# Three homes for the inner halves of an expert tile, and its second layer placed behind the first layer of the tile after next

## The chip, the core and the metric

The kernel runs on one core of one Trainium2 chip. The time is that of one execution on the device, in microseconds. The core has five engines that run side by side, each through its own list of instructions in the order written, and that wait for each other at semaphores: TensorE (PE, with its weight loads shown apart as PEld), VectorE (DVE), ScalarE (ACT), GpSimd (POOL) and SyncE (SP, which here only starts transfers).

## What is computed

Four sequences of 512 tokens with 128 features go through an alignment (a dynamic time warping against 77 context rows, with its way traced back) whose result is added to `x`, and then through a mixture of experts. The change touches the experts alone:

```python
scores = sigmoid(xf @ gate_w + bias)                 # 2048 tokens, 8 experts
top_scores, top_idx = top_k(scores, 2)               # each token goes to 2 experts
up = einsum('th,ehi->tei', xf, up_w) + up_b          # 128 -> 512
hact = gelu(up)
eo = einsum('tei,eih->teh', hact, down_w) + down_b   # 512 -> 128
combined = einsum('teh,te->th', eo * 0.1, w)
shared = (gelu(xf @ sw_up + sb_up) @ sw_down + sb_down) * 0.1
out = shared + combined                              # then scaled by its peak, and x is added
```

## The kernel before

All five instruction lists are written by hand; no scheduler moves anything. After the routing GpSimd scatters the tokens' rows, sorted by expert, into a DRAM buffer (L618). Meanwhile TensorE does the shared layer (`shared`, L944). Then comes the expert stage: 23 tiles (`EXPERT_TILES`) of 256 rows, each wholly of one expert, in a pipeline over all engines. Products are made in f16 halves: a value is split into a high and a low half, and each product is three matmuls (`three_passes`, L917 to L919).

For tile j the steps are these, in the order in which the data goes through them:

- SP loads its rows into `x_row` (`load`, L509), two homes; it waits until tile j - 2 is turned and GpSimd has kept its places.
- GpSimd copies weights and target places out of the rows (`keep_place`, L626, L627).
- TensorE turns the rows (`turn`, L958, two transposes).
- ScalarE writes the high half (`x_high`, L765), DVE the low one (`x_low`, L1280), which signals `xT_ready`.
- TensorE does the first layer (`up`, 12 matmuls of 256 columns, two signals `up_done`). The weights' address is computed from a register with the tile's expert.
- ScalarE applies Gelu (`gelu`, L773, four instructions) into `hid`; DVE splits that into `hid_hi` (L1286) and `hid_lo` (L1288) (`hid_halves`, signals `hid_ready`).
- TensorE does the second layer (`down`, 24 matmuls of 128 columns, one signal `y_done`); its wait for `hid_ready` stands at an address instruction of TensorE's list.
- ScalarE scales the result into one of four rows `y_row` (`y_copy`, L782), which waits until the scatter of tile j - 4 out of the same row has landed.
- GpSimd scatters it to `expert_dram` (L640, two indirect DMAs).

`hid`, `hid_hi` and `hid_lo` have two homes each (`SLOTS`, L61). TensorE's loop (L992) does, in step j, `down`(j - 2), `up`(j), `turn`(j + 2); ScalarE's loop (L790) `y_copy`(j - 2), `gelu`(j), `x_high`(j + 2); DVE's loop (L1294) `hid_halves`(j), `x_low`(j + 2). GpSimd's loop (L633) does `keep_place`(j + 4) and then the two scatters of tile j. `down` writes one of two PSUM banks (`Y_BANKS`), so `down`(j) overwrites what `y_copy`(j - 2) has read.

When all scatters have landed, SP and ScalarE read `expert_dram` back token by token, TensorE adds it up (L1008), and the result is scaled and written out.

Of the kernel before, what the change touches and what calls it, by code (L numbers as in the profile page):

```python
# [23 lines left out]
F16 = mybir.dt.float16  # L24
# [3 lines left out]
ACT = mybir.ActivationFunctionType  # L28
# [32 lines left out]
SLOTS = 2  # L61
Y_SLOTS = 4
HALVES = 2
ET = 2 * P
PARTS = ET // P
TILES_EACH = B * S // ET
# [5 lines left out]
def build(nc, x, ctx_in, gate_w, gate_b, up_w, up_b, down_w, down_b, sw_up, sb_up, sw_down, sb_down, out):  # L72
    with ExitStack() as stack:
# [143 lines left out]

        x_flat = x_sb[:].rearrange("p n d -> p (n d)")
        result, at = within(x_flat, 0, (B, TPB, H))
        hid, at = within(arena_f, 0, (SLOTS, HALVES, I * PARTS // HALVES))  # L220
        hid_hi, at = within(arena_d, TILES * H, (SLOTS, HALVES, I * PARTS // HALVES), F16)
        shared_hi = [within(arena_b, b * NCH * S // 2, (NCH, S), F16)[0] for b in range(B - 1)]
        shared_hi.append(within(arena_f, 2 * B * S, (NCH, S), F16)[0])
        y_row, at = within(arena_d, at, (Y_SLOTS, PARTS, H))
        xT_hi, at = within(arena_d, at, (SLOTS, ET), F16)
        S_LAST = at
        xT_lo, at = within(arena_a, TILES * P, (SLOTS, ET), F16)
        hid_lo, at = within(arena_g, 0, (SLOTS, HALVES, I * PARTS // HALVES), F16)
        shared_g, at = within(arena_g, at, (2, S))
        shared_lo = []  # L230
        for b in range(B - 1):
            half, at = within(arena_g, at, (NCH, S), F16)
            shared_lo.append(half)
        shared_lo.append(within(arena_d, S_LAST, (NCH, S), F16)[0])
        x_row, at = within(arena_g, at, (SLOTS, PARTS, H + 2))
        row_and_place2, at = within(arena_c, 0, (TILES, H + 2))
        weight = row_and_place[:, :, H + 1], row_and_place2[:, :, H + 1]
        padding = sb("padding", [P, H + 2])
# [409 lines left out]
        def _(act):  # L648
# [118 lines left out]
            def gelu(j, k):  # L767
                for m in range(HALVES):
                    act.wait_ge(up_done, j * HALVES + (m + 1))
                    for q in range(NCH // HALVES):  # L770
                        cols = slice(q * ET, (q + 1) * ET)
                        bias = tile_bias[:, j:j + 1, m * (NCH // HALVES) + q]
                        last = act.activation(hid[:, k, m, cols], banks[UP_BANK + HALVES * k + m][:, cols], ACT.Gelu,  # L773
                                              bias=bias, scale=1.0 / WSCALE)
                    last.then_inc(gelu_done, 1)

# [13 lines left out]
            for j in range(EXPERT_TILES + SLOTS):  # L790
                if j == EXPERT_TILES - 1:
                    act.wait_ge(place_kept, EXPERT_TILES)
                if j >= SLOTS:
                    y_copy(j - SLOTS)
                if j < EXPERT_TILES:
                    gelu(j, j % SLOTS)
                if j + SLOTS < EXPERT_TILES:
                    x_high(j + SLOTS, j % SLOTS)

# [12 lines left out]
        def _(pe):  # L812
# [103 lines left out]
            def three_passes(o, a_hi, a_lo, b_hi, b_lo, start, stop):  # L916
                pe.matmul(o, a_hi, b_hi, start=start, stop=False)  # L917
                pe.matmul(o, a_hi, b_lo, start=False, stop=False)  # L918
                return pe.matmul(o, a_lo, b_hi, start=False, stop=stop)  # L919
# [29 lines left out]
                    if b >= 2:  # L949
                        shared_down(b - 2)  # L950

            expert_reg = [pe.alloc_register(f"expert{k}") for k in range(SLOTS)]

            def turn(j, k):

# [4 lines left out]

            def up(j, k):

                pe.reg_load(expert_reg[k], tile_expert[0:1, j:j + 1])
                e = pe.snap(expert_reg[k], min_val=0, max_val=E - 1)
                pe.wait_ge(xT_ready, j + 1)
                for m in range(HALVES):
                    for q in range(NCH // HALVES):
                        c = m * (NCH // HALVES) + q
                        o = banks[UP_BANK + HALVES * k + m][:, q * ET:(q + 1) * ET]
                        w = bass.ds(e * I + c * P, P)  # L970
                        mm = three_passes(o, up_hi[:, w], up_lo[:, w], xT_hi[:, k, :], xT_lo[:, k, :], True, True)
                    mm.then_inc(up_done, 1)

            def down(j, k):

                e = pe.snap(expert_reg[k], min_val=0, max_val=E - 1)
                pe.wait_ge(hid_ready, j * HALVES + HALVES)
                for n in range(PARTS):
                    for c in range(NCH):
                        w = bass.ds(e * I + c * P, P)  # L980
                        m, q = c // (NCH // HALVES), c % (NCH // HALVES)
                        h = slice(q * ET + n * P, q * ET + (n + 1) * P)
                        mm = three_passes(banks[Y_BANKS[k]][:, n * H:(n + 1) * H], hid_hi[:, k, m, h], hid_lo[:, k, m, h],
                                          down_hi[:, w], down_lo[:, w], c == 0, c == NCH - 1)
                mm.then_inc(y_done, 1)

# [3 lines left out]
            for j in range(SLOTS):  # L990
                turn(j, j)
            for j in range(EXPERT_TILES + SLOTS):  # L992
                if j >= SLOTS:
                    down(j - SLOTS, j % SLOTS)
                if j < EXPERT_TILES:
                    up(j, j % SLOTS)
                if j + SLOTS < EXPERT_TILES:
                    turn(j + SLOTS, j % SLOTS)

            pe.wait_ge(gelu_done, EXPERT_TILES * HALVES)  # L1000
            for b in range(B):
# [12 lines left out]
        def _(dve):  # L1014
# [277 lines left out]
            for j in range(SLOTS):  # L1292
                x_low(j, j)
            for j in range(EXPERT_TILES):  # L1294
                hid_halves(j, j % SLOTS)
                if j + SLOTS < EXPERT_TILES:
                    x_low(j + SLOTS, j % SLOTS)

# [41 lines left out]
```

## Time and profile before

| | |
|---|---|
| three runs | 296.72, 302.98, 307.83 us (median 302.98) |
| profiled execution | 298.46 us, of which the traced span is 296.8 |
| TensorE busy | 181.3 us (61%) |
| VectorE busy | 189.4 us (64%) |
| ScalarE busy | 128.9 us (43%) |
| GpSimd busy | 108.5 us (37%) |
| expert stage | about 187.7 to 279.2 us of the span |
| granted TensorE clock | 0.811 of full speed over the span, 1.00 from 205 to 258 us |

Busy is the time in which an engine executes; register, branch, semaphore and DMA-issuing instructions don't count. In the rows, "idle before" is the time in which the engine did nothing ahead of an instruction, and "<-" names what ended it, as far as the profile tells; "issue" means that nothing it shows was waited for, "remote" that the releaser is unknown to it. Matmuls are pipelined: one of 128 columns is listed with 0.22 us, but the next starts 0.06 us after it. Shares over the whole span are means over stages with different limits.

### The profile page before, as it was taken

What the parts mean: (1) busy time and instruction counts of PE and PEld (TensorE: products, weight loads), DVE (VectorE), ACT (ScalarE), POOL (GpSimd) and SP (SyncE); (2) the same over time, 40 slices, a digit from 0 to 9 for tenths busy, and PEclk for the clock granted to TensorE, in tenths of its full rate; (3) what the DMA queues carried; (4) which work ended last, traced back from release to release, by engine and by line L of the source; (5) the groups of instructions that cost most, each with busy time, mean ns of one, the idle gap of its engine ahead of it and who ended that gap; (6) DMA issues with size and microseconds to landing.
All of it is one profiled execution on the core that took longest, in us unless ns stands there. A gap on an engine that the chain in (4) does not pass through costs nothing.

```text
span 296.8 us, 5194 instructions
## 1 busy us (share of the span) xinstructions
PE 181.3 (61%) x1302; PEld 116.5 (39%) x1303; DVE 189.4 (64%) x915; ACT 128.9 (43%) x334; POOL 108.5 (37%) x201
## 2 busy tenths in 40 slices
PE   1690089990000026650877990698899898895972
PEld 0340034430000015540322330487788787784730
DVE  3843999999927726848198640286667758773035
ACT  5450049940003050681464400457657657663023
POOL 8100030000000040110777776136677668685200
PEclk9998559998555555555589996699999999999897
DMA  6003999994230000000111111222222222100184
GB/s 196 0 20 91 136 304 326 214 158 68 55 62 3 1 2 2 1 0 0 46 47 45 53 45 54 72 65 75 66 75 73 73 71 72 63 14 3 26 257 141
DMA packets 39747, 22.83 MB, mean 77 GB/s; under 512 B 14796, under 2 KB 36787, under 8 KB 39719
## 3 DMA queue, kind: packets, MB, share of 16 engines
q1 hardware_dynamic: 34712, 16.93, 25.2%
q0 software_dynamic: 2496, 4.24, 4.4%
q10 hardware_dynamic: 2511, 1.33, 1.6%
q8 instruction: 12, 0.20, 0.3%
q14 instruction: 16, 0.13, 0.2%
HBM read 12.51 MB, written 10.89 MB: 79 GB/s over the span
## 4 chain that ended last, share of the span: by engine, by line
issue 37%; DVE 26%; PE 17%; ACT 7%; DMA 7%; another core or an unknown queue 4%; POOL 1%; SPq 0%; POOLq 0%; ACTq 0%; DVEq 0%
DVE arena_b L1071 7%; DVE edge L1062 4%; PE bank L919 4%; ACT arena_f L773 3%; DVE arena_g L1288 3%; PE bank L917 3%; DVE arena_f L1066 3%; PE bank L918 3%; DVE arena_c L1063 3%; PE bank L1008 2%; DVE arena_d L1286 2%; DVE arena_f L1073 2%; ACT arena_d L782 2%; PE bank L828 2%
## 5 line engine op out<-in xcount | busy, mean ns | idle before, releaser
L640 POOL DMA_INDIRECT expert_dram<-arena_d,result_place x46 | 48.9, 1063 | 27.3 <-ACT arena_d L782 18.9
L917 PE MATMUL bank<-down_hi,arena_d 128*128 x184 | 34.9, 222 | 10.2 <-DVE arena_g L1288 9.6
L773 ACT ACTIVATE arena_f<-bank,tile_bias 128x256 f32<-128x256 f32 x92 | 37.0, 498 | 2.8 <-PE bank L919 2.7
L1286 DVE CAST arena_d<-arena_f 128x512 f16<-128x512 f32 x46 | 20.2, 439 | 23.0 <-ACT arena_f L773 17.8
L918 PE MATMUL bank<-down_lo,arena_d 128*128 x184 | 34.0, 219 | 0.5 <-issue 0.5
L919 PE MATMUL bank<-down_hi,arena_g 128*128 x184 | 34.0, 220 | 0.5 <-issue 0.5
L1288 DVE TENSOR_TENSOR arena_g<-arena_f,arena_d 128x512 f16<-128x512 f32 x46 | 32.5, 707 | 1.6
L918 PE MATMUL bank<-arena_a,up_hi 128*128 128x256 f16 (+1 forms) x108 | 32.3, 299 | 0.0
L864 PE MATMUL bank<-arena_b,minus_one 128*128 (+1 forms) x26 | 3.9, 185 | 42.7 <-issue 42.7
L599 POOL COPY met_at<-arena_b 32x3 f16 (+1 forms) x26 | 3.9, 181 | 67.7 <-DVE arena_b L1131 63.5
L1071 DVE TENSOR_TENSOR_SCAN arena_b<-arena_c,edge,arena_a 64x33 f32<-64x33 f32 x92 | 25.6, 278 | 4.6 <-DMA arena_a<-dist_dram 4.6
L782 ACT ACTIVATE arena_d<-bank,result_weight 128x128 f32<-128x128 f32 x46 | 14.7, 379 | 29.1 <-PE bank L919 15.7
L917 PE MATMUL bank<-arena_d,up_hi 128*128 128x256 f16 x92 | 25.5, 277 | 0.7 <-DVE arena_a L1280 0.7
L919 PE MATMUL bank<-arena_d,up_lo 128*128 128x256 f16 x92 | 25.4, 276 | 0.0
L618 POOL DMA_INDIRECT sorted_dram<-row_and_place,slot x16 | 17.6, 1098 | 15.4 <-DVE slot L1246 10.8
L917 PEld LDWEIGHTS bank<-down_hi,arena_d 128*128 128x128 f16 x184 | 17.9, 97 | 13.0 <-issue 12.3
L864 PEld LDWEIGHTS bank<-arena_b,minus_one 128*128 128x128 f16 x26 | 2.7, 104 | 44.6 <-issue 44.4
L1280 DVE TENSOR_TENSOR arena_a<-bank,arena_d 128x256 f16<-128x256 f32 x23 | 9.5, 414 | 14.8 <-ACT arena_d L765 14.8
L919 PEld LDWEIGHTS bank<-down_hi,arena_g 128*128 128x128 f16 x184 | 18.0, 98 | 1.5 <-issue 1.5
L918 PEld LDWEIGHTS bank<-down_lo,arena_d 128*128 128x128 f16 x184 | 17.9, 98 | 1.2 <-issue 0.5
L618 POOL DMA_INDIRECT sorted_dram<-arena_c,slot x16 | 16.4, 1023 | 4.9 <-issue 4.9
L1066 DVE TENSOR_TENSOR arena_f<-arena_b,arena_c 64x32 f16<-64x32 f32 x91 | 16.1, 177 | 0.0
(235 smaller groups left out, 460.0 us busy)
## 6 DMA issues: line engine op xcount, KB each, us to landing
sorted_dram<-padding SPq DMA_DIRECT2D x1, 2990.0 KB, 20.8
arena_g<-sorted_dram SPq DMA_DIRECT2D x23, 130.0 KB
arena_d<-in_L_ffn_up_w SPq DMA_DIRECT2D x6, 256.0 KB, 5.3
arena_d<-in_L_ffn_down_w SPq DMA_DIRECT2D x5, 256.0 KB, 5.8
x_sb<-in_x SPq DMA_DIRECT2D x4, 256.0 KB, 4.5
arena_b<-expert_dram SPq DMA_DIRECT2D x4, 256.0 KB, 5.5
arena_c<-expert_dram ACTq DMA_DIRECT2D x4, 256.0 KB, 6.1
out<-x_sb SPq DMA_DIRECT2D x4, 256.0 KB, 2.3
```

Source lines behind the costliest of these rows:

```text
L618: pool.indirect_dma_start(out=sorted_dram.ap(), in_=src[:, t, :], in_offset=None, out_offset=bass.IndirectOffsetOnAxis(ap=slot[:, k * TILE ...
L640: pool.indirect_dma_start(out=expert_dram.ap(), in_=y_row[:, j % Y_SLOTS, n, :], in_offset=None, out_offset=bass.IndirectOffsetOnAxis(ap=p ...
L773: last = act.activation(hid[:, k, m, cols], banks[UP_BANK + HALVES * k + m][:, cols], ACT.Gelu, bias=bias, scale=1.0 / WSCALE)
L782: last = act.activation(y_row[:, j % Y_SLOTS, n], banks[Y_BANKS[j % SLOTS]][:, n * H:(n + 1) * H], ACT.Copy, scale=result_weight[:, j * PA ...
L917: pe.matmul(o, a_hi, b_hi, start=start, stop=False)
L918: pe.matmul(o, a_hi, b_lo, start=False, stop=False)
L919: return pe.matmul(o, a_lo, b_hi, start=False, stop=stop)
L1062: dve.stream_shuffle(edge[:, s % 2:s % 2 + 1], cost[:, s, W:W + 1], to_right).then_inc(inputs_ready, 1)
L1066: dve.tensor_tensor(goes_left[:, s - 1], cost[:, s, 0:W], best[:, s - 1, 1:W + 1], ALU.is_lt).then_inc(compared, 1)
L1071: dve.tensor_tensor_scan(cost[:, s + 1, :], best[:, s, :], dsk[:, s, :], edge[:, s % 2:s % 2 + 1], ALU.min, ALU.add).then_inc(cost_ready, 1)
L1286: dve.tensor_copy(hid_hi[:, k, m, :], hid[:, k, m, :]).then_inc(hid_hi_ready, 1)
L1288: dve.tensor_tensor(hid_lo[:, k, m, :], hid[:, k, m, :], hid_hi[:, k, m, :], ALU.subtract).then_inc(hid_ready, 1)
```

## The change

The inner values `hid`, `hid_hi`, `hid_lo` get three homes each, used in turn by j mod 3, and TensorE's expert register likewise. Room for that is made by moving `x_row` from one arena to another. In TensorE's loop `down`(j - 2) moves from ahead of `up`(j) to behind `turn`(j + 2); in ScalarE's loop `gelu`(j) moves ahead of `y_copy`(j - 2). The last two `down`s get a wait for `y_row_ready`, since for them no later `x_high` stands between.

```diff
+HID_SLOTS = 3
-        hid, at = within(arena_f, 0, (SLOTS, HALVES, I * PARTS // HALVES))
-        hid_hi, at = within(arena_d, TILES * H, (SLOTS, HALVES, I * PARTS // HALVES), F16)
+        hid, at = within(arena_f, 0, (HID_SLOTS, HALVES, I * PARTS // HALVES))
+        hid_hi, at = within(arena_d, TILES * H, (HID_SLOTS, HALVES, I * PARTS // HALVES), F16)
...
-        hid_lo, at = within(arena_g, 0, (SLOTS, HALVES, I * PARTS // HALVES), F16)
+        x_row, at = within(arena_a, at, (SLOTS, PARTS, H + 2))
+        hid_lo, at = within(arena_g, 0, (HID_SLOTS, HALVES, I * PARTS // HALVES), F16)
...
-        x_row, at = within(arena_g, at, (SLOTS, PARTS, H + 2))
...
             for j in range(EXPERT_TILES + SLOTS):
                 if j == EXPERT_TILES - 1:
                     act.wait_ge(place_kept, EXPERT_TILES)
+                if j < EXPERT_TILES:
+                    gelu(j, j % SLOTS)
                 if j >= SLOTS:
                     y_copy(j - SLOTS)
-                if j < EXPERT_TILES:
-                    gelu(j, j % SLOTS)
                 if j + SLOTS < EXPERT_TILES:
                     x_high(j + SLOTS, j % SLOTS)
...
             def down(j, k):
-                e = pe.snap(expert_reg[k], min_val=0, max_val=E - 1)
+                i = j % HID_SLOTS
+                if j >= EXPERT_TILES - SLOTS:
+                    pe.wait_ge(y_row_ready, j - SLOTS + 1)
+                e = pe.snap(expert_reg[i], min_val=0, max_val=E - 1)
                 pe.wait_ge(hid_ready, j * HALVES + HALVES)
...
             for j in range(EXPERT_TILES + SLOTS):
-                if j >= SLOTS:
-                    down(j - SLOTS, j % SLOTS)
                 if j < EXPERT_TILES:
                     up(j, j % SLOTS)
                 if j + SLOTS < EXPERT_TILES:
                     turn(j + SLOTS, j % SLOTS)
+                if j >= SLOTS:
+                    down(j - SLOTS, j % SLOTS)
...
             for j in range(EXPERT_TILES):
-                hid_halves(j, j % SLOTS)
+                hid_halves(j, j % HID_SLOTS)
                 if j + SLOTS < EXPERT_TILES:
                     x_low(j + SLOTS, j % SLOTS)
```

TensorE at the point where its loop reaches step 2, before. The transposes into bank 7 are `turn`(3), bank 5 takes `down`(0); the matmuls with `up_lo` ahead of them end `up`(1).

```order
L919 MATMUL bank3<-arena_d,up_lo 128x256
L958 MATMUL bank7<-ident,arena_g 128x128 [waits x_row_in1]
L958 MATMUL bank7<-ident,arena_g 128x128
L917 ISA [waits hid_ready]
L917 MATMUL bank5<-down_hi,arena_d 128x128
L918 REGISTER_ALU
L918 MATMUL bank5<-down_lo,arena_d 128x128
```

The same point in the changed kernel, whose line numbers are one higher; bank 0 takes `up`(2).

```order
L920 MATMUL bank3<-arena_d,up_lo 128x256
L959 MATMUL bank7<-ident,arena_a 128x128 [waits x_row_in1]
L959 MATMUL bank7<-ident,arena_a 128x128
L964 TENSOR_LOAD tile_expert
L918 ISA [waits xT_ready]
L918 MATMUL bank0<-arena_d,up_hi 128x256
L919 MATMUL bank0<-arena_a,up_hi 128x256
```

Behind `turn`(3) now stands the load of the expert's number and the wait for `xT_ready` of tile 2; `down`(0) with its wait for `hid_ready` comes after `up`(2) and `turn`(4).

ScalarE in the middle of its loop, before: L782 is `y_copy`, L773 `gelu`, L765 `x_high`.

```order
L765 ACTIVATE arena_d<-bank4 128x256 [waits xT_in_psum]
L782 ACTIVATE arena_d<-bank6,result_weight 128x128 [waits y_done]
L782 ACTIVATE arena_d<-bank6,result_weight 128x128
L773 ACTIVATE arena_f<-bank2,tile_bias 128x256 [waits up_done]
L773 ACTIVATE arena_f<-bank2,tile_bias 128x256
L773 ACTIVATE arena_f<-bank3,tile_bias 128x256 [waits up_done]
L773 ACTIVATE arena_f<-bank3,tile_bias 128x256
L765 ACTIVATE arena_d<-bank7 128x256 [waits xT_in_psum]
```

The same step in the changed kernel (lines one higher).

```order
L766 ACTIVATE arena_d<-bank4 128x256 [waits xT_in_psum]
L774 ACTIVATE arena_f<-bank2,tile_bias 128x256 [waits up_done]
L774 ACTIVATE arena_f<-bank2,tile_bias 128x256
L774 ACTIVATE arena_f<-bank3,tile_bias 128x256 [waits up_done]
L774 ACTIVATE arena_f<-bank3,tile_bias 128x256
L783 ACTIVATE arena_d<-bank6,result_weight 128x128 [waits y_done]
L783 ACTIVATE arena_d<-bank6,result_weight 128x128
L766 ACTIVATE arena_d<-bank7 128x256 [waits xT_in_psum]
```

`y_copy` with its wait for `y_done` has moved behind `gelu`; `x_high` stays last in the step, now right behind `y_copy`.

## Rows read from the trace of the kernel before

**Rows 1.** Groups by line, 186 to 279.3 us: busy us, mean ns | idle before.

```profile
L640 POOL DMA_INDIRECT expert_dram<-arena_d,result_place x46 | 48.9, 1063 | 27.3 <-ACT arena_d L782 18.9 <-issue 8.4
...
L917 PE MATMUL bank<-down_hi,arena_d 128*128 x184 | 34.9, 222 | 10.2 <-DVE arena_g L1288 9.6 <-issue 0.5
```

**Rows 2.** Busy us (count) of PE, PEld, DVE, ACT, POOL by stretch; first, last of five.

```profile
205.19:215.89 10.70, 9.36 (x116) 8.40 (x115) 7.56 (x16) 6.96 (x21) 7.61 (x13) 1.00 0.23 66
...
247.97:258.68 10.71, 9.41 (x117) 8.42 (x116) 7.55 (x16) 7.07 (x21) 7.61 (x12) 1.00 0.25 76
```

**Rows 3.** Timeline of GpSimd in one stretch: start us, us, what [idle before].

```profile
212.67 1.21 POOL L640 DMA_INDIRECT expert_dram<-arena_d,result_place  x1 [1.86 <-ACT arena_d L782]
...
215.89 1.26 POOL L640 DMA_INDIRECT expert_dram<-arena_d,result_place  x1 [0.16 <-issue]
...
218.92 0.98 POOL L640 DMA_INDIRECT expert_dram<-arena_d,result_place  x1 [0.16 <-issue]
...
221.31 0.20 POOL L627 CAST result_place<-arena_g 128x2 uint32<-128x2 f32 x1
223.37 1.21 POOL L640 DMA_INDIRECT expert_dram<-arena_d,result_place  x1 [1.86 <-ACT arena_d L782]
```

**Rows 4.** Timeline of TensorE: `down`(4), `up`(6), `turn`(8); ends of later `down`s.

```profile
207.52 0.22 PE L917 MATMUL bank<-down_hi,arena_d 128*128 x1
...
208.81 0.22 PE L919 MATMUL bank<-down_hi,arena_g 128*128 x1
208.86 0.27 PE L917 MATMUL bank<-arena_d,up_hi 128*128 128x256 f16 x1
...
210.39 0.22 PE L917 MATMUL bank<-down_hi,arena_d 128*128 x1
...
215.04 0.23 PE L917 MATMUL bank<-down_hi,arena_d 128*128 x1 [1.28 <-DVE arena_g L1288]
...
219.50 0.22 PE L919 MATMUL bank<-down_hi,arena_g 128*128 x1
```

**Rows 5.** Timeline of ScalarE: `y_copy`(4), `gelu`(6), `x_high`(8), `y_copy` of tiles 6, 7.

```profile
211.21 0.62 ACT L782 ACTIVATE arena_d<-bank,result_weight 128x128 f32<-128x128 f32 x2 [2.33 <-remote]
211.72 1.57 ACT L773 ACTIVATE arena_f<-bank,tile_bias 128x256 f32<-128x256 f32 x4
213.15 0.42 ACT L765 ACTIVATE arena_d<-bank 128x256 f16<-128x256 f32 x1
...
217.22 0.62 ACT L782 ACTIVATE arena_d<-bank,result_weight 128x128 f32<-128x128 f32 x2 [1.41 <-PE bank L919]
...
221.91 0.62 ACT L782 ACTIVATE arena_d<-bank,result_weight 128x128 f32<-128x128 f32 x2 [2.01 <-remote]
```

**Rows 6.** Waits: who waited for whom, us in total, times, longest; 186 to 279.3 us.

```profile
ACT arena_d L782 <- remote: 10.4, 5, 2.3
```

**Rows 7.** Timeline, all engines: end of the shared layer.

```profile
177.74 0.38 PE L919 MATMUL bank<-arena_f,down_lo 128*128 128x512 f16 x1
...
183.20 0.97 POOL L618 DMA_INDIRECT sorted_dram<-arena_c,slot  x1 [0.30 <-issue]
...
186.39 0.60 ACT L749 ACTIVATE arena_d<-bank 128x512 f32<-128x512 f32 x1 [6.47 <-remote]
```

**Rows 8.** Timeline of DVE, then GpSimd: `x_low`(2) and the second tile's scatter.

```profile
194.01 0.41 DVE L1280 TENSOR_TENSOR arena_a<-bank,arena_d 128x256 f16<-128x256 f32 x1
...
201.97 1.21 POOL L640 DMA_INDIRECT expert_dram<-arena_d,result_place  x1 [1.60 <-ACT arena_d L782]
```

**Rows 9.** Timeline of GpSimd: the last scatters.

```profile
269.36 1.21 POOL L640 DMA_INDIRECT expert_dram<-arena_d,result_place  x1 [2.31 <-ACT arena_d L782]
...
275.74 0.98 POOL L640 DMA_INDIRECT expert_dram<-arena_d,result_place  x1 [1.32 <-issue]
```

**Rows 10.** Timeline of DVE: starts of the high halves of tile 6.

```profile
212.60 0.43 DVE L1286 CAST arena_d<-arena_f 128x512 f16<-128x512 f32 x1 [2.03 <-ACT arena_f L773]
...
213.67 0.46 DVE L1286 CAST arena_d<-arena_f 128x512 f16<-128x512 f32 x1
```

More of the change, by code:

```diff
@@ L772, in gelu @@
                         bias = tile_bias[:, j:j + 1, m * (NCH // HALVES) + q]
-                        last = act.activation(hid[:, k, m, cols], banks[UP_BANK + HALVES * k + m][:, cols], ACT.Gelu,
+                        last = act.activation(hid[:, j % HID_SLOTS, m, cols], banks[UP_BANK + HALVES * k + m][:, cols], ACT.Gelu,
                                               bias=bias, scale=1.0 / WSCALE)
@@ L950, in shared @@
                         shared_down(b - 2)
-            expert_reg = [pe.alloc_register(f"expert{k}") for k in range(SLOTS)]
+            expert_reg = [pe.alloc_register(f"expert{k}") for k in range(HID_SLOTS)]
             def turn(j, k):
@@ L961, in up @@
             def up(j, k):
-                pe.reg_load(expert_reg[k], tile_expert[0:1, j:j + 1])
-                e = pe.snap(expert_reg[k], min_val=0, max_val=E - 1)
+                pe.reg_load(expert_reg[j % HID_SLOTS], tile_expert[0:1, j:j + 1])
+                e = pe.snap(expert_reg[j % HID_SLOTS], min_val=0, max_val=E - 1)
                 pe.wait_ge(xT_ready, j + 1)
@@ L974, in down @@
             def down(j, k):
-                e = pe.snap(expert_reg[k], min_val=0, max_val=E - 1)
+                i = j % HID_SLOTS
+                if j >= EXPERT_TILES - SLOTS:
+                    pe.wait_ge(y_row_ready, j - SLOTS + 1)
+                e = pe.snap(expert_reg[i], min_val=0, max_val=E - 1)
                 pe.wait_ge(hid_ready, j * HALVES + HALVES)
@@ L982, in down @@
                         h = slice(q * ET + n * P, q * ET + (n + 1) * P)
-                        mm = three_passes(banks[Y_BANKS[k]][:, n * H:(n + 1) * H], hid_hi[:, k, m, h], hid_lo[:, k, m, h],
+                        mm = three_passes(banks[Y_BANKS[k]][:, n * H:(n + 1) * H], hid_hi[:, i, m, h], hid_lo[:, i, m, h],
                                           down_hi[:, w], down_lo[:, w], c == 0, c == NCH - 1)
```

## The prediction

> **What bounds the kernel now.** I read three views of the expert stage, from the first expert matmul to the last scatter. The groups by line give the bait: the first matmul of `down` waits 9.6 us for DVE L1288, the inner halves [rows 1]. The busy time by stretch shows that the stage repeats: five stretches of three tiles each take 10.7 us [rows 2]. The timeline of one such stretch, engine by engine, then tells who paces it.
>
> On GpSimd the stretch is one unbroken run of scatters and `keep_place`: tile 4 from 212.67, tile 5 from 215.89, tile 6 from 218.92, the last copy over at 221.51. Then it stands idle 1.86 us until the scatter of tile 7 at 223.37 [rows 3]. So 8.84 us of work and 1.86 us of idleness make the 10.70.
>
> On TensorE one tile is `down` 1.34 us (207.52 to 208.86), `up` and `turn` together 1.53 us (to 210.39) [rows 4]: 2.87 us, 8.61 for three tiles. It has 2.09 us to spare in every stretch, and the 1.28 us for which it waits at 215.04 for the halves [rows 4] come out of that.
>
> What ends GpSimd's idleness is `y_copy` (L782), and `y_copy` itself waits for TensorE's signal. That signal is late. The last matmul of `down`(4) begins at 208.81 and takes 0.22 us; ScalarE, waiting for it alone, starts at 211.21, 2.18 us after. For `down`(7) the same: 219.50 plus 0.22, and ScalarE starts at 221.91 after 2.01 us idle [rows 4, 5]. There are five such waits, 10.4 us [rows 6]; the view names no releaser for them. In the shared layer the last matmul ends at 178.12, nothing but scatters runs until 184.17, and ScalarE starts at 186.39 [rows 7]. In each case the signal comes when a long run of scatters is over (221.51, then 221.91). Why, no row says; I take it as found: **a signal that falls due late in a run of scatters is held until the run ends.** Signals due earlier in a run get through: `y_copy`(6) starts at 217.22, 4.55 us into it, and there the view does name the matmul that released it [rows 5]. The hold costs 1.86 us of GpSimd each time: 0.40 until the signal, 0.62 for `y_copy`, 0.84 until the scatter starts.
>
> GpSimd's idle times add up to 14.5 us: 1.60 before tile 1, five of 1.86, 2.31 before tile 20, 1.32 before tile 22 [rows 3, 8, 9]. What the change can win must be found among them; TensorE's 9.6 us are another account.
>
> **The change, part by part.** The sum is made against the profiled execution, 298.46 us (span 296.8). The three runs shown have a median of 302.98; the four executions together have their middle at 300.7, and I carry the sum's difference over to that.
>
> *The first tiles.* `down`(0) no longer stands ahead of `up`(2) and `turn`(4) but behind them. It waits now for halves that are written when DVE turns to x_low(2) at 194.01; `up`(2) will wait for x_low(2) itself, 0.41 us more [rows 8]. Then `up`(2) and `turn`(4) take 1.53 us. So y_done(0), and with it the first scatter, comes 1.5 to 1.9 us later; a `down` right after its wait starts slowly (the instructions that compute its addresses wait with it), which one that finds its halves ready need not. I take **+1.4 us**, bounds 1.2 and 1.9. GpSimd does not make this up by itself.
>
> *The middle.* Take the moment R at which a held signal arrives (211.2 now). Behind it ScalarE will have `y_copy`(4), 0.51 to the next start, x_high(8) 0.42, then `gelu`(7) 1.57 and `y_copy`(5) [rows 5]. x_low(8) is written at R + 1.4, `up`(8) with `turn`(10) runs to R + 3.0, `down`(6) to R + 4.4. x_low(9) stands on DVE behind the halves of tile 7, two of 1.07 us [rows 10] after the first part of a `gelu` that starts at R + 0.8, so it is written at R + 4.3; `up`(9) with `turn`(11) runs to R + 6.0, `down`(7) to R + 7.35. Now `down`(7) ends at 219.72, R + 8.5. The new order thus makes y_done(7) due 1.15 us earlier, 5.9 us into the run (which starts at R + 1.47) instead of 7.05. That is just ahead of the scatter that now holds it (218.92). I expect it to slip through: runs of four tiles, held at the fifth. From tile 1 to the end there are then five holds (before tiles 5, 9, 13, 17, 21) instead of five, 2.31 and 1.32: 9.3 against 12.9 us, **-3.6 us**. Bounds: -1.3 if runs stay at three tiles and only the last stall goes, since `gelu`(22) now stands ahead of `y_copy`(20) and `down`(22) no longer waits for its halves; -14.5 if no signal is held.
>
> *The waits.* `down`(21) and `down`(22) wait for `y_copy`(19) and `y_copy`(20), ahead of bank reuse. Queued behind are only the last sums of TensorE, for which by_token must land first. Cover: `up`(22) and two `down`s, 4.0 us, against 0.62 of `y_copy`; without cover 0.6 us on the path. I count nothing, and up to 0.6. x_high(j + 2) and with it DVE's x_low now stand behind `y_copy`(j - 2), thus behind the signal of `down`(j - 2); the walk above has that in it. The third home, the moved x_row and the third register issue nothing: the count of matmuls, activations, casts and DMAs is the same.
>
> Sum: +1.4 - 3.6 = **-2.2 us**, 296.3 for the profiled execution; at the middle of the executions 298.5.
>
> *A rule against my reading.* TensorE is busy 9.4 of 10.70 us and its weight loads 8.4, GpSimd 7.6 [rows 2]; by these shares TensorE is the fullest. The Trainium skill (Perfetto Trace Analysis, Identifying the Most-Contended Engine) says to work on the engine with the highest occupancy, and for TensorE to go by the share of weight loads; by it the 9.6 us of TensorE's waits would come back, 288.9 for the profiled execution. But GpSimd's run lasts 8.84 us in each stretch [rows 3] although 7.6 are counted as busy; what lies between two scatters counts as idle. So I keep to the timeline and let the rule stand as the first rival.
>
> **The rivals.** (1) *TensorE paces, or nothing is held any more:* all 14.5 us of GpSimd's idleness go, less the late start: -13.1, 287.6 us. For it: the shares above; against it: TensorE's spare 2.09 us in each stretch. (2) *Slower: the hold strikes earlier.* y_done(j - 2) will stand behind `up`(j) and `turn`(j + 2), 1.53 us later against its own halves. If the signal of a run's third tile falls due after about 6 us and is held, runs shrink to two tiles: 3.22 for the first, 3.03 less the 0.16 ahead of the next scatter for the second, 1.86 idle, 3.98 us a tile against 3.57, over 18 tiles +7.4, with start and end +7.5: 308.2. It decides where a run's third tile is not scattered right behind its second. Against it: in the walk y_done(6) is due at R + 4.4. (3) *Scatters stretch.* They take 1.21 to 1.26 us beside DVE's casts and 0.98 otherwise [rows 3]; the mean is 1.063 [rows 1]. If DVE's work, no longer in gaps, lies beside all 46, that is +9.1 us; half of it +4.5, 305. The Trainium skill (Advanced Engine Details and Errata, VectorE Performance Modes) says that VectorE's second port is shared with GpSimd and that the two block each other; the rows agree. (4) *Nothing moves:* runs stay at three tiles, +1.4 - 1.3: 300.8. (5) Longer runs, of five or six: two holds fewer, 295.
>
> **Chances.** Runs of four 0.32, (4) 0.27, (5) 0.10, (1) 0.13, (2) 0.12, (3) 0.06. The forecast is the likeliest, 298.5. A run of this kernel differs from the next by about 2%, and less than that, some 6 us, a measurement cannot tell from no change. Over 2% faster are (1) and a good part of (5), with the long end of the first: 0.23; over 2% slower (2) and half of (3), with some for what I did not see: 0.17; within 2%: 0.60. The range 289 to 309 takes in the first case, (2), (3) at half, (4) and (5); it leaves out (1) and the far end of (3). The likeliest case alone has 296 to 302.
>
> **What would show it.** Right: in the new profile TensorE's wait for DVE L1288 nearly gone, a wait at `up` for x_low in its place, GpSimd's first scatter 1.2 to 1.9 us later, and GpSimd idle about 1.9 us once in four tiles. The walk is wrong if the stretch between two idle times still has three tiles, or two. The reading that GpSimd paces is wrong if tiles are scattered closer than 2.75 us apart (tile 6 with its 0.16) or if GpSimd idles for a signal that came promptly. The held signals are misread if `y_copy` waits 2 us while no scatter runs.

## The result and the profile after

The changed kernel takes 301.45 us in the median (300.16 to 312.99, ten runs) against 297.23 us (296.24 to 307.83, ten runs): a ratio of 1.0137, 95% interval 1.0087 to 1.0186. It is 1.4% or 4.1 us slower, less than the 2% that count as a difference, but clearly so. The forecast was 298.5 us and 0.7% faster. The profiled execution of the changed kernel took 313.34 us; it starts its first expert matmul at 199.78 us of its span, 12.1 later than before (187.69), since signals of the shared layer came late in it (ScalarE waited 9.9 us for one of them). So I compare it with before stage by stage.

The first fence has the groups by line of the expert stage of the changed kernel, 199 to 291 us. Its lines stand one to four higher than before: L640 is L641, L782 is L783, L917 is L918, L1280 is L1284, L1008 is L1012.

```profile
L641 POOL DMA_INDIRECT expert_dram<-arena_d,result_place x46 | 47.7, 1036 | 31.7 <-ACT arena_d L783 22.4 <-issue 9.3
...
L918 PE MATMUL bank<-down_hi,arena_d 128*128 x184 | 33.7, 220 | 1.8 <-ACT arena_d L783 1.2 <-issue 0.6
...
L918 PE MATMUL bank<-arena_d,up_hi 128*128 128x256 f16 x92 | 25.3, 274 | 4.0 <-DVE arena_a L1284 3.9
```

Against [rows 1], TensorE's 9.6 us of waiting for the inner halves at `down` are gone, and 3.9 us for x_low at `up` have come. That is what the change set out to do. But GpSimd now waits 22.4 us for `y_copy`, where it waited 18.9.

Next the stretch from one idle time of GpSimd to the next (columns as in [rows 2]), and GpSimd's own timeline in it.

```profile
222.03:229.36 7.33, 6.44 (x76) 5.51 (x76) 5.10 (x10) 4.60 (x15) 4.83 (x9) 1.00 0.21 61
```

```profile
222.03 0.98 POOL L641 DMA_INDIRECT expert_dram<-arena_d,result_place  x1 [1.75 <-ACT arena_d L783]
223.31 0.98 POOL L641 DMA_INDIRECT expert_dram<-arena_d,result_place  x1 [0.30 <-issue]
...
224.81 1.20 POOL L641 DMA_INDIRECT expert_dram<-arena_d,result_place  x1 [0.16 <-issue]
226.32 0.99 POOL L641 DMA_INDIRECT expert_dram<-arena_d,result_place  x1 [0.30 <-issue]
227.29 0.21 POOL L627 COPY result_weight<-arena_a 128x2 f32<-128x2 f32 x1
227.42 0.21 POOL L628 CAST result_place<-arena_a 128x2 uint32<-128x2 f32 x1
229.36 0.98 POOL L641 DMA_INDIRECT expert_dram<-arena_d,result_place  x1 [1.74 <-ACT arena_d L783]
```

In [rows 3] three tiles stood between two idle times; here there are two. 5.60 us of work (222.03 to 227.63) and 1.74 of idleness make 7.33, 3.67 us a tile against 3.57. The idle time is the same kind as before, only more frequent. Why it comes, TensorE's and ScalarE's timelines show (two engines, one fence each), with the row of the waits for the whole stage.

```profile
224.88 0.22 PE L920 MATMUL bank<-down_hi,arena_g 128*128 x1
224.97 0.28 PE L918 MATMUL bank<-arena_d,up_hi 128*128 128x256 f16 x1
...
226.18 0.27 PE L920 MATMUL bank<-arena_d,up_lo 128*128 128x256 f16 x1
227.08 0.44 PE L959 MATMUL bank<-ident,arena_a 128*128 128x128 f32 x2 [0.63 <-DMA arena_a<-sorted_dram]
```

```profile
223.53 1.64 ACT L774 ACTIVATE arena_f<-bank,tile_bias 128x256 f32<-128x256 f32 x4
227.90 0.62 ACT L783 ACTIVATE arena_d<-bank,result_weight 128x128 f32<-128x128 f32 x2 [2.73 <-remote]
228.41 0.38 ACT L766 ACTIVATE arena_d<-bank 128x256 f16<-128x256 f32 x1
```

```profile
ACT arena_d L783 <- remote: 24.7, 9, 2.8
```

The last matmul of a `down` starts at 224.88 and ends at 225.10; `y_copy`, for which ScalarE waits alone since 225.17, starts at 227.90, just after GpSimd's last copy (227.63). The signal was held 2.8 us. There are nine such waits, 24.7 us, against five and 10.4 [rows 6]. And x_high (228.41) now stands behind that `y_copy`, so x_low and the next `up` wait for the held signal too.

The second place is the end. First the changed kernel's last matmuls, then those of before, then the granted clock while the last sums run (before, then after).

```profile
291.06 1.05 PE L1008 MATMUL bank<-ident,arena_d 128*128 128x128 f32 x8
296.44 2.08 PE L1012 MATMUL bank<-arena_b,ident 128*128 128x512 f32 x2 [4.33 <-DMA arena_c<-expert_dram]
298.31 1.91 PE L1012 MATMUL bank<-arena_c,ident 128*128 128x512 f32 x2
300.02 1.56 PE L1012 MATMUL bank<-arena_b,ident 128*128 128x512 f32 x2
301.42 1.02 PE L1012 MATMUL bank<-arena_c,ident 128*128 128x512 f32 x2
```

```profile
281.30 1.05 PE L1004 MATMUL bank<-ident,arena_d 128*128 128x128 f32 x8
283.85 1.12 PE L1008 MATMUL bank<-arena_b,ident 128*128 128x512 f32 x2 [1.49 <-DMA arena_c<-expert_dram]
284.81 1.02 PE L1008 MATMUL bank<-arena_c,ident 128*128 128x512 f32 x2
```

```profile
283.80:286.00 2.20, 2.15 (x5) 1.05 (x6) 0.13 (x1) 0.00 (x0) 0.00 (x0) 1.00 1.15 346
```

```profile
296.40:298.50 2.10, 2.06 (x3) 1.03 (x4) 0.00 (x0) 0.00 (x0) 0.00 (x0) 0.50 1.15 345
```

TensorE now has the shared layer's sums done at 292.11, stands idle for 4.33 us, and meets the last sums at granted clock 0.50, its lower level of 1.2 GHz: 9.45 us for them in the chain that ended last, where before they took 7.15 after 1.49 us of idleness at clock 1.00.

```profile
296.44 9.45 PE bank L1012 x16
```

```profile
283.85 7.15 PE bank L1008 x16
```

### The profile page after: what moved, and what is told of

Read it like the earlier page. It is cut to its first block, busy times and chain, and to the rows that moved or that the text cites. A ratio compares the mean times of both kernels' runs of the same rounds, so it can differ in the third digit from the quotient of the medians.

```text
span 311.6 us, 5195 instructions
## 1 busy us (share of the span) xinstructions
PE 185.3 (59%) x1302; PEld 115.0 (37%) x1303; DVE 189.7 (61%) x915; ACT 127.7 (41%) x334; POOL 105.0 (34%) x201
## 4 chain that ended last, share of the span: by engine, by line
DVE 27%; PE 21%; ACT 19%; another core or an unknown queue 14%; issue 10%; DMA 6%; DVEq 1%; ACTq 0%; SPq 0%
ACT arena_f L774 7%; DVE arena_b L1075 6%; PE bank L920 4%; DVE edge L1066 4%; PE bank L918 4%; ACT arena_d L783 3%; PE bank L919 3%; PE bank L1012 3%; DVE arena_f L1070 3%; DVE arena_c L1067 3%; ACT row_and_place L730 2%; DVE arena_f L1077 2%; PE bank L938 1%; ACT arena_d L766 1%
## 5 line engine op out<-in xcount | busy, mean ns | idle before, releaser
L641 POOL DMA_INDIRECT expert_dram<-arena_d,result_place x46 | 47.7, 1036 | 31.7 <-ACT arena_d L783 22.4
L918 PE MATMUL bank<-down_hi,arena_d 128*128 x184 | 33.7, 220 | 1.8 <-ACT arena_d L783 1.2
L920 PE MATMUL bank<-down_hi,arena_g 128*128 x184 | 33.2, 219 | 2.1 <-issue 2.0
L918 PE MATMUL bank<-arena_d,up_hi 128*128 128x256 f16 x92 | 25.3, 274 | 4.0 <-DVE arena_a L1284 3.9
L783 ACT ACTIVATE arena_d<-bank,result_weight 128x128 f32<-128x128 f32 x46 | 14.8, 386 | 31.2 <-remote 24.7
L1284 DVE TENSOR_TENSOR arena_a<-bank,arena_d 128x256 f16<-128x256 f32 x23 | 9.5, 419 | 24.7 <-ACT arena_d L766 24.7
L619 POOL DMA_INDIRECT sorted_dram<-row_and_place,slot x16 | 16.6, 1036 | 15.4 <-DVE slot L1250 10.8
L918 PE MATMUL bank<-arena_a,up_hi 128*128 128x512 f16 x16 | 7.6, 472 | 21.4 <-ACT arena_g L757 20.2
L918 PEld LDWEIGHTS bank<-down_hi,arena_d 128*128 128x128 f16 x184 | 17.9, 97 | 4.9 <-issue 4.4
L757 ACT ACTIVATE arena_g<-bank,up_bias 128x512 f32<-128x512 f32 x16 | 10.8, 686 | 17.9 <-remote 10.7
```

The costliest lines, as they stand in the source:

```text
L619: pool.indirect_dma_start(out=sorted_dram.ap(), in_=src[:, t, :], in_offset=None, out_offset=bass.IndirectOffsetOnAxis(ap=slot[:, k * TILE ...
L641: pool.indirect_dma_start(out=expert_dram.ap(), in_=y_row[:, j % Y_SLOTS, n, :], in_offset=None, out_offset=bass.IndirectOffsetOnAxis(ap=p ...
L757: act.activation(shared_g[:, n % 2, :], banks[S_UP_BANKS[n % 2]][:], ACT.Gelu, bias=up_bias[:, E, n % NCH:n % NCH + 1], scale=1.0 / WSCALE ...
L783: last = act.activation(y_row[:, j % Y_SLOTS, n], banks[Y_BANKS[j % SLOTS]][:, n * H:(n + 1) * H], ACT.Copy, scale=result_weight[:, j * PA ...
```

## The experiments

Two theories were to be told apart. **H**: TensorE's signals are held while GpSimd scatters, and the new order has them fall due where they are held. **C**: TensorE's clock at the end. Their rivals stand with each run. "Stage" is the time from the first `turn` to the start of the last scatter, "tail" from there to the end of the span, all in us, read from the starts in each profile.

| kernel | first turn to first scatter | first to last scatter | stage | tail |
|---|---|---|---|---|
| before | 9.96 | 79.37 | 89.3 | 19.7 |
| before, second profile (e5) | 9.08 | 77.76 | 86.8 | 19.2 |
| changed | 10.62 | 79.59 | 90.2 | 21.7 |
| changed, second profile (e1) | 10.55 | 81.52 | 92.1 | 20.9 |
| e2, homes only | 9.08 | 82.43 | 91.5 | 19.1 |
| e3, ScalarE's order back | 11.28 | 90.77 | 102.1 | 21.1 |
| e4, TensorE's order back | 11.20 | 94.68 | 105.9 | 19.2 |
| e6, sums later | 10.56 | 79.58 | 90.1 | 19.5 |
| e12, idle matmuls | 10.55 | 79.91 | 90.5 | 19.4 |
| e7, x_high first, sums later | 10.62 | 76.63 | 87.3 | 20.6 |
| e9, keep_place between scatters, waited for | 10.56 | 82.32 | 92.9 | 19.2 |
| e10, the same in before | 9.09 | 78.19 | 87.3 | 19.6 |
| e11, e9 with x_high first | 10.55 | 85.81 | 96.4 | 19.7 |
| e13, e9 without the wait | 10.56 | 83.17 | 93.7 | 21.1 |
| e14, e9 in every second tile | 10.56 | 86.53 | 97.1 | 21.3 |
| e15, e13 in before | 9.09 | 80.91 | 90.0 | 19.3 |
| e16, e14 in before | 9.08 | 77.86 | 86.9 | 19.5 |
| e17, wait ahead of a tile | 10.56 | 80.75 | 91.3 | 19.5 |
| e18, e17 with x_high first | 11.69 | 79.78 | 91.5 | 20.7 |

The means of the two profiles each make the stage 3.1 us longer (91.1 against 88.1) and the tail 1.8 (21.3 against 19.5), together 4.9; the timed difference is 4.1. So both places count, and the account closes to within what one profile differs from the next; that what lies ahead of the first turn cost both kernels alike in the timed runs is assumed, not shown. Each run from e2 on stands here with one profile, while the two profiles of one kernel differ by 2.5 and 1.9 us in the stage. Where no ratio is given below, the times of a run were too spread for one by what lies ahead of the first turn, and I read the stage.

**e1 and e5, both kernels again.** No edit.

> The changed kernel as it is, once more, so that its expert stage can be read in an execution whose early stages take as long as those of before. Theory H (held signals, two-tile runs): GpSimd idles 1.75 us once in two tiles, 7.35 us a stretch, from the second or third tile to the end; 300 to 303 us. Rival S (the first profile of the changed kernel was disturbed in the expert stage too, and the 1.4 % come from the start and the last tiles): runs of three or four tiles between idle times, 10.7 us or more a stretch.

> The kernel before as it is, on the same chip as the next three, for its stages. Theory H: stretches of three tiles, 10.7 us; first turn to last scatter 89.3 us; last scatter to end 19.7 us with the last sums (L1008) at 7.15 us. What differs from run to run lies ahead of the first turn, where the shared layer's signals wait for the end of the scatters into sorted_dram: 3.5 us between the last of these and the first turn in the profile of before, 18 in that of after. Rival M (chips differ in the expert stage too): other pitches than 10.7.

e1 fell into two-tile stretches from tile 1 on, 7.45 us each, with eleven held waits of `y_copy`, 32.3 us: H, not S. e5 had stretches of three tiles again (4.41 + 3.22 + 3.03 = 10.66 us), but in its second half also longer runs, and a shorter stage. So the number of tiles in a run is not fixed by the order alone in the kernel before; in the changed one, in e6 and in e12 it was two from tile 1 to tile 18.

**e2, e3, e4: the parts of the change apart.** e2 has neither new order; in e3 ScalarE's loop, in e4 TensorE's is put back:

```diff
 e3, ScalarE
-    gelu(j)
     y_copy(j - SLOTS)
+    gelu(j)
     x_high(j + SLOTS)
 e4, TensorE
+    down(j - SLOTS)
     up(j)
     turn(j + SLOTS)
-    down(j - SLOTS)
```

> Only the three homes, the third register and x_row's new place; both orders, TensorE's and ScalarE's, as before. Theory H: as before, 297 us (ratio 0.997 to 1.003), stretches of three tiles. Rival M (the new places in SBUF cost time, by what scatters and casts share): 300 us or more, scatters longer than 1063 ns in the mean.

> ScalarE's order as before (y_copy, gelu, x_high), all else changed: TensorE runs down(j-2) behind up(j) and turn(j+2). So gelu(j) waits for down(j-2) too. Theory H (TensorE's order sets at which scatter of a run its signals fall due): stretches of two tiles stay, 300 to 304 us. Rival A (it is y_copy standing behind the four activations of gelu, 1.5 us): back to three tiles and 297 us.

> TensorE's order as before (down(j-2), up(j), turn(j+2)), all else changed: ScalarE runs gelu(j) ahead of y_copy(j-2), and every down waits for the y_copy of the tile two before, which has emptied its bank. Theory H: stretches of three tiles come back, 296 to 299 us. Rival A: slower than before, 300 to 304 us, y_copy 1.5 us later in each tile.

e2 ran in stretches of three for its first twelve tiles (4.54 + 3.24 + 3.04 = 10.82 us) and then in shorter ones; its stage of 91.5 is not that of before, though its scatters are no longer (1056 ns in the mean) and its tail is as before. So H's "as before" missed, and rival M is not excluded: on the same chip the changed kernel's stage was 92.1. How much of the longer stage is the orders' and how much comes with the homes stays open. e3 and e4 both missed by far. With one order alone the stage takes 102 and 106 us, 11 and 15 more than the changed kernel's mean of 91.1. In e4 every `down` also waits for the `y_copy` of two tiles before, so it is not the order alone that differs. Below, ScalarE in e4: it runs tiles in pairs and then waits 4.2 us at `gelu` for a held signal of `up`, whose last matmul ended at 245.35, with nothing else to do.

```profile
243.04 0.48 ACT L766 ACTIVATE arena_d<-bank 128x256 f16<-128x256 f32 x1
247.72 1.57 ACT L774 ACTIVATE arena_f<-bank,tile_bias 128x256 f32<-128x256 f32 x4 [4.20 <-remote]
```

So neither H's "TensorE's order sets it" nor A's "ScalarE's order sets it" is right alone: the two orders have to match, and which signal of TensorE the hold strikes, `y_done` or `up_done`, depends on both.

**e6 and e12: the tail.**

```diff
 e6
+            pe.wait_ge(y_row_ready, EXPERT_TILES)      # ahead of the shared layer's sums
 e12
+            for k in range(4):                         # behind them
+                pe.matmul(banks[XT_BANKS[0]][:], ident[:], accT[:, 0:S], start=True, stop=True)
```

> The changed kernel, with TensorE's sums of the shared layer (L1006, L1008) made to wait for the last y_copy. Theory C (the tail of the changed kernel lost 2 us because TensorE had its sums done 4.3 us ahead of the landing rows, idled, and ran the last sums L1012 at granted clock 0.5): TensorE idles 2 us instead of 4.3 to 5.1, the last sums take 7.2 us instead of 8.7 to 9.5, and the time falls by about 2 us, ratio to before 1.005 to 1.01. Rival W (the tail is longer because the last scatters land later): the last sums as long as before the edit, no gain, or a loss of some us if the sums now end after the landing.

> The changed kernel with the four idle matmuls of TensorE alone, behind the sums of the shared layer. Theory C (TensorE's granted clock falls to 0.5 because it stands idle 4.3 to 5.1 us before the last sums): TensorE idles 1 to 2 us there, L1012's sums take 7.2 us instead of 8.7 to 9.5, 2 us less than the changed kernel. Rival W: the sums keep their length, or are late by what the idle matmuls take.

Theory C holds in both. The rows are the first of the last sums in e6, then in e12, then e6's granted clock.

```profile
289.93 1.12 PE L1013 MATMUL bank<-arena_b,ident 128*128 128x512 f32 x2 [0.53 <-DMA arena_c<-expert_dram]
```

```profile
298.81 1.12 PE L1014 MATMUL bank<-arena_b,ident 128*128 128x512 f32 x2 [0.88 <-DMA arena_c<-expert_dram]
```

```profile
289.90:292.00 2.10, 2.07 (x5) 1.05 (x6) 0.05 (x1) 0.00 (x0) 0.00 (x0) 1.00 1.15 346
```

With the idle time cut to 0.53 and 0.88 us the clock is 1.00 in both, the last sums take 7.15 and 7.22 us, and the tail is 19.5 and 19.4, as before. As time, e6 measured a ratio of 1.0119 (1.0024 to 1.0214) to before: it agrees with a gain of 1.5 to 2 us, which that interval is too wide to show.

**e8: GpSimd busy, but no scatters.** Each scatter becomes four copies of its rows into a scratch tile.

> The changed kernel with each scatter of the expert stage replaced by four copies on GpSimd of the same 128 x 128 rows into a scratch tile (no result rows reach memory; expert_dram is cleared early by one transfer): GpSimd as busy as before, but it makes no descriptors. Theory H in the form that scatters hold TensorE's signals: no wait of y_copy on an unnamed releaser in the expert stage, signals at once, tiles 2.9 to 3.3 us apart. Rival G (any unbroken work of GpSimd holds them): waits of 2 us and more stay.

```profile
L789 ACT ACTIVATE arena_d<-bank,result_weight 128x128 f32<-128x128 f32 x46 | 14.3, 367 | 39.1 <-PE bank L927 39.1
```

All waits of `y_copy` now end with a matmul that the view names, none with an unnamed releaser; each `y_copy` that waited started 0.03 to 0.05 us after the end of the last matmul. So GpSimd's being busy does not by itself hold them. But in this run each copy waits at a semaphore for the copy before it; whether the scatters themselves hold the signals, or their following one another without such a stop, is not separated here. The second half of the expectation failed: tiles did not come 2.9 to 3.3 us apart, since x_row was freed late and `turn` waited 18.8 us for its loads. So this run says nothing on the pace without holds.

**e7: x_high out from behind the held signal**, with e6's wait; every `down` also waits for the `y_copy` of two tiles before.

```diff
     gelu(j)
+    x_high(j + SLOTS)
     y_copy(j - SLOTS)
-    x_high(j + SLOTS)
```

> As the run before, and ScalarE runs gelu(j), x_high(j+2), y_copy(j-2): x_high no longer waits behind the y_copy whose signal is held (each down waits for the y_copy of two tiles before, to have its bank empty). Theory H with order as the cause of the two-tile stretch: up(j+2) and the down behind it come about 1 us earlier after each held signal, y_done(even + 1) falls due inside the second scatter of a run and not in the third, and stretches get three tiles or more: 3 to 6 us less than the run before. Rival B (all of TensorE's signals in a run are held in any case): stretches of two tiles stay, and y_copy comes 0.4 us later: 7.35 to 7.75 us a stretch, 0 to 4 us more.

```profile
ACT arena_d L783 <- remote: 6.7, 4, 2.2
```

Held waits fell from 24.7 to 6.7 us and runs grew to four to nine tiles: the stage is 2.9 us shorter than e6's, as H said, a little more than two profiles of one kernel differ. Scatters took 1090 ns in the mean instead of 1037, which gave back 2.4 us, and the last sums took 8.54 us, because TensorE was ahead again and idled 3.4 us. The ratio to before is 1.0095 (1.0044 to 1.0147): still slower, and not told apart from e6.

**e9, e10, e11: a place where signals can leave.** keep_place moves between a tile's two scatters, and the second waits for it.

```diff
                 for n in range(PARTS):
+                    if n == 1 and j + ahead < EXPERT_TILES:
+                        keep_place(j + ahead)
+                        pool.wait_ge(place_kept, j + ahead + 1)
                     pool.indirect_dma_start(...
```

> The changed kernel with one move on GpSimd: keep_place (two small copies, for a tile four further on) stands between the two scatters of a tile instead of ahead of them, and the second scatter waits for it. The work is the same; the two scatters no longer follow one another without a break. Theory D (held signals leave where GpSimd's scatters are broken by something else): y_done of every second tile leaves about 1.5 us sooner, at the break inside the second tile, y_copy is done before GpSimd runs dry, and the 1.75 us of idleness in each 7.35 us go: 3.0 to 3.3 us a tile, 8 us or more off the expert stage. Rival E (the hold lasts until GpSimd runs dry, wherever its breaks are): stretches of two tiles as before, 7.3 to 7.6 us.

> The same move in the kernel before. Theory D: its 1.86 us of idleness once in three tiles go, 9.3 of 10.7 us or so a stretch, 4 to 9 us faster than before. Rival E: stretches of three tiles and 10.7 us, ratio 0.99 to 1.01.

> The changed kernel with keep_place between the scatters, ScalarE in the order gelu(j), x_high(j+2), y_copy(j-2), and four idle matmuls of TensorE (3.4 us, into a bank that is free by then) between the sums of the shared layer and the last sums. Theories D and C together: an expert stage of 80 us or less from first turn to last scatter, last sums 7.2 us, 5 us or more below the changed kernel. Theory E: some 87 us for the stage as in the run with x_high first, and only the tail's 2 us less.

The rows are GpSimd's timeline in e9, and ScalarE's.

```profile
238.55 0.39 POOL L628 CAST result_place<-arena_a 128x2 uint32<-128x2 f32 x1
239.72 0.98 POOL L642 DMA_INDIRECT expert_dram<-arena_d,result_place  x1 [0.78 <-POOL result_place L628]
241.01 0.98 POOL L642 DMA_INDIRECT expert_dram<-arena_d,result_place  x1 [0.30 <-issue]
```

```profile
239.45 0.62 ACT L784 ACTIVATE arena_d<-bank,result_weight 128x128 f32<-128x128 f32 x2 [1.34 <-PE bank L921]
...
243.15 0.62 ACT L784 ACTIVATE arena_d<-bank,result_weight 128x128 f32<-128x128 f32 x2 [1.34 <-PE bank L921]
```

In e9 the hold is gone: `y_copy` follows its matmul at once. The time is not. GpSimd stands 0.78 us in each tile for its own copies, which makes 3.7 us a tile, and `turn` waits 9.9 us in all for x_row, which is freed later. In e10 it is 3.45 us a tile, evenly, and the ratio is 1.0091 (1.0004 to 1.0178). Theory D is right on the mechanism and wrong on the price. e11 was worse still, 1.0388 (1.0287 to 1.0488), with 14.4 us of waiting for x_row.

**e13 to e18: cheaper breaks.** e13 and e15 leave out the wait, e14 and e16 keep break and wait for odd tiles only, e17 and e18 leave keep_place where it was and wait for it ahead of even tiles (e18 with e7's order). All but e15 and e16 have e12's idle matmuls.

> The changed kernel with keep_place between the two scatters of each tile, but without the wait for it (and with the four idle matmuls at the end). In the run where the second scatter waited for keep_place, every signal of TensorE left at once, and GpSimd was the bound at 3.67 us a tile, of it 0.78 for that wait. Theory K (the two small copies between scatters are enough to let signals out): 2.9 to 3.1 us a tile, 70 to 74 us from the first to the last scatter instead of 79.6. Theory L (signals leave only where GpSimd stands and waits): y_copy waits 2 to 2.8 us again, stretches of two tiles, 79 to 81 us.

> The changed kernel with keep_place and the wait for it between the two scatters of every second tile only (odd j, the tiles in which the changed kernel's signals are held), ahead of the scatters in the others; idle matmuls at the end. Theory L: one wait of 0.78 us lets the held signals out in time, so that a stretch of two tiles takes 5.8 us of work and 0.8 of waiting: 6.4 to 6.8 us instead of 7.35, 70 to 75 us from the first to the last scatter. Rival E2 (the signals are let out at the wrong moment, and GpSimd runs dry as well): 7.5 to 8.2 us a stretch.

> The kernel before with keep_place between the two scatters, without a wait. Theory K: 2.9 to 3.2 us a tile instead of 3.57, 67 to 72 us from the first to the last scatter (79.4 before, 77.8 in its second profile). Theory L: as the kernel before, 77 to 80 us.

> The kernel before with keep_place and the wait for it between the scatters of every second tile. With a wait in each tile GpSimd was bound at 3.45 us a tile and no TensorE signal was held over 1.1 us or so. Theory L: 3.1 to 3.3 us a tile, 71 to 76 us from first to last scatter, 3 to 6 us faster than before. Rival E2: 77 us or more, no gain.

> The changed kernel with keep_place where it was, ahead of a tile's scatters, so that x_row is freed no later; but in every second tile (even j, the second tile of each pair) the first scatter waits for the copies of keep_place just issued, some 0.6 us; idle matmuls at the end. In the run with such a wait inside each tile TensorE's signals left at once, but there x_row came late. Theory L: y_done of the odd tile, now due 0.3 us into the third scatter of a run, falls due while GpSimd still stands, y_copy is done 2.7 us sooner, GpSimd does not run dry behind the second tile: 6.4 to 6.9 us in place of 7.35 for two tiles, first to last scatter 71 to 77 us. Rival E3 (the signals of up, due 0.7 and 1.4 us behind, are held then and GpSimd runs dry a tile later): 7.3 to 7.9 us, no gain.

> As the run before, with ScalarE in the order gelu(j), x_high(j+2), y_copy(j-2), which alone took the stage from 90.1 to 87.3 us (first turn to last scatter). If both act: under 84 us for the stage, about 294 us in an undisturbed execution. Theory B/E3: 86 to 90 us, 297 to 300 us.

None came near its hopeful end. e15 tells most: with copies but no wait, the hold is there as in the kernel before (first row), with the waits of e16 it is mostly gone (second).

```profile
ACT arena_d L782 <- remote: 15.7, 7, 2.8
```

```profile
ACT arena_d L786 <- remote: 3.9, 2, 2.0
```

So in the kernel before it is the standing still, not a different instruction between scatters, that lets signals out. In e13 there were few holds without a wait, but GpSimd ran dry in most tiles there, since `turn` waited for x_row (10.1 us), so it doesn't speak against this. e14 had 10.6 us of such waits. In e17 the pairs settled so that the wait fell where GpSimd stood idle anyway (1.73 us, tile after tile) and changed nothing: a miss that tests nothing. e18 did not keep e7's gain. The lowest run of e16, 295.31 us, lies under the lowest of the kernel before beside it, 301.88, but its four runs reach up to 310.15 and its stage, 86.9, is that of before's second profile. No version was shown faster than the kernel before.

The idle matmuls did not always give the tail back. In e14 TensorE still stood idle for 3.91 us and the last sums took 8.84 us; in e13 it was 2.27 us and 8.85, while in e9, with 2.85 us of idleness and no idle matmuls, they took 7.15 at clock 1.00. So the length of the idle time right ahead does not settle the clock alone. In e18 the last sums followed the idle matmuls without a gap and began 7.85 us after the last scatter (6.41 in e12), with a tail of 20.6.

## Why the prediction was wrong

**The step that failed** is in the middle part. It took from [rows 5] that "Signals due earlier in a run get through", held that against rival (2) ("in the walk y_done(6) is due at R + 4.4"), and so came to "I expect it to slip through: runs of four tiles, held at the fifth." The walk's times were good: it had the `down` behind the next `up` due at R + 4.4, and in the changed kernel, with R at 220.57 (the start of the `y_copy` that a held signal let go), it is due at 225.10, R + 4.5. But that very signal, 3.07 us into the run that began at 222.03, was held to the run's end. I had read from [rows 5], where `y_copy`(6) starts 4.55 us into a run, that depth in the run decides. It doesn't: a signal due less deep was held. Nor had the signal for `y_copy`(6) come at once. The last matmul of `down`(6) was this:

```profile
216.63 0.22 PE L919 MATMUL bank<-down_hi,arena_g 128*128 x1
```

It ended at 216.85, and ScalarE started 0.37 us later, just after the end (217.15) of the scatter running then, where e8 shows 0.03 to 0.05. So it was held too, but only to the end of one scatter. What lets one signal out inside a run and not another, the runs leave open; they show that standing still lets them out (e9, e10, e16), and that with copies in the place of scatters none was held (e8). The term of -3.6 us became +0.2 against the profile it was worked out from (first to last scatter, 79.59 against 79.37) and +2.0 in the means of the two profiles (80.6 against 78.6). How much of that the new orders cost is open, since e2 took 82.43 with the homes alone.

**A term that was missing:** "Queued behind are only the last sums of TensorE, for which by_token must land first", counted at nothing and up to 0.6 us. TensorE did wait once, 1.2 us, for `y_copy`, hidden as said. But the new order has it finish its sums 2.1 us after the last scatter (292.11 against 289.99) instead of 5.3 (282.35 against 277.03), and the idle time so made cost the clock: 7.15 us became 9.45 and 8.74. I had named the cover and not asked what state the engine is in when the cover ends. The Trainium skill (TensorE: Matmul & The Clock Gate, What's actually happening) says that the array's clock is gated down when TensorE idles; the trace agrees, at clock 0.50 after 4.33 us and 1.00 after 1.49.

**Rival (2) was the case that came, at another price.** Runs shrank to two tiles, but 3.67 us a tile, not 3.98. Its two tiles were priced at 3.22 + 2.87 us of work; they take 5.60, because only one scatter in four is stretched (1.20 us) and the mean fell from 1063 to 1036 ns. Its condition, a signal due after about 6 us, was wrong as above. Rival (3), longer scatters throughout, did not come.

**Right, in part:** the first tiles. First turn to first scatter went from 9.96 to 10.62 us, and from 9.08 in the second profile of before to 10.55: +0.7, below the stated 1.2 to 1.9, and +1.5, against +1.4. Also right: TensorE's wait moved from the halves to x_low, and the stall before tile 20 [rows 9] is gone; the one before tile 22 is gone in the first profile, and 1.10 us of it stand in the second. GpSimd paces and TensorE doesn't: no two tiles were scattered closer than 2.75 us apart as long as keep_place stood between them (2.78 at the least in the changed kernel). By the rule that I set against this, of the fullest engine, the 9.6 us of TensorE's waits should have come back; they went, and the time rose.

## What to carry to other kernels

TensorE's 9.6 us of waiting lay off the pacing engine, and taking them away gained nothing; it moved when TensorE's signals fell due, and that can cost. Before a reorder, list for each engine not only what it will wait for but where it will newly stand idle: here TensorE, idle ahead of the matmul chain at the program's end, paid for it with the clock, and a few idle matmuls (e12) or a later start of hidden work (e6) gave that back, though in e13 and e14 the same idle matmuls did not. Where a repair adds a wait to the pacing engine (0.78 us a tile here), sum it over all tiles before hoping for what it frees.

## What the runs showed of the hardware

**TensorE's signals are held during GpSimd's scatters, and not only in the expert stage.** In e2 the shared layer's last matmul of one `down` began at 169.04 (0.63 us) and ScalarE, waiting for it alone, started 16 us later, 4 us past the last scatter into sorted_dram (180.92 to 181.88):

```profile
169.04 0.63 PE L920 MATMUL bank<-arena_b,down_lo 128*128 128x512 f16 x1
```

```profile
185.85 0.60 ACT L750 ACTIVATE arena_d<-bank 128x512 f32<-128x512 f32 x1 [17.71 <-remote]
```

Between the last of those scatters and the first `turn` lie 3.5 us in the first profile of before, 15.4 in its second, and up to 23.2 in the others. That is more than anything the change does, and a place to work on next; no run here tried it. The Trainium skill (Perfetto Trace Analysis, Tensor Engine Instruction (MATMUL, LD_WEIGHTS)) says that a matmul's end in the profile is an estimate and that its signal is pushed once PSUM has acknowledged the bytes. The rows agree so far: the held matmuls look like all others, 0.22 us, and the delay shows only in who waits for them.

**How long a scatter takes is not set by DVE's work alone.** The casts and subtractions of DVE are the same in all these kernels, yet the mean scatter took 988 ns in e9, 987 in e10, and 1145 in e13, whose only difference from e9 in the stage is the missing wait. What differs, as far as the rows show, is when the two meet. The delays of TensorE's signals differ with it: over all profiles with scatters, the waiting `y_copy`s whose matmuls ended inside a scatter of 1.39 or 1.40 us started at most 0.07 us later (14 cases), those inside one of 1.26 to 1.28 us at most 0.18 us after that scatter's end (25 cases), while inside scatters of 0.98 or 1.20 us delays went up to 3.0 us. Whether the stretching lets the signals out, no run tests.
